# Zero-padded contraction in three softmax attentions, and unread products around the first row products of the last one

## What was changed

The operands of the products get all 128 partitions. Rows 72 to 124 are zero (or hold the page mask in rows 72 to 103), the maxima and the ones move to rows 125 to 127. Row products now contract over 125 rows, key products over 128. GpSimd clears partitions 64 to 127 of each operand buffer before the loads write them: in the norm stages ahead of the first buffer's loads, and inside the attention stage for the two other buffers, whose loads wait for it. In in7 PE gets 12 unread products (128 rows, 512 columns, bf16) at its end, a7 begins with 6 more, ahead of the wait for the queries, and behind each of the first `ORU + 4` row products stands one of 256 columns. Their results are read by nobody.

```diff
-ROWS = PROD_ROWS + PARTS
+MAX_ROW = P - PARTS
+ZERO_FROM = 64
...
+    def zero_rows(self, eng, cleared):
+
+        for half in range(2):
+            eng.wait_ge(self.c.half_stored[half], self.c.half_stores[half])
+        for n in range(1, BUFS):
+            self.c.nc.gpsimd.memset(self.room[n][ZERO_FROM:P, :], 0.0).then_inc(cleared, 1)
+            eng.wait_ge(cleared, n)
...
             ops.second_half(sp)
+            sp.wait_ge(s_zero, 1)
             ops.load(sp, 1, 0)
...
                 if n == 0:
                     ops.load(sp, 1, 1)
+                    sp.wait_ge(s_zero, BUFS - 1)
                     ops.constant_rows(sp)
...
+            pool.wait_ge(s_mask, 2)
+            ops.zero_rows(pool, s_zero)
...
-                nc.tensor.matmul(c.bank(bank)[:, 0:hi - lo], q_buf[g % BUFS][0:PROD_ROWS, at:at + P],
-                                 k_buf[g % BUFS][0:PROD_ROWS, keys:keys + hi - lo], start=True, stop=True).then_inc(s_rs, 1)
+                nc.tensor.matmul(c.bank(bank)[:, 0:hi - lo], q_buf[g % BUFS][0:MAX_ROW, at:at + P],
+                                 k_buf[g % BUFS][0:MAX_ROW, keys:keys + hi - lo], start=True, stop=True).then_inc(s_rs, 1)
...
-                    ins = nc.tensor.matmul(c.bank(KEY_BANK + 2 * (unit % 2) + m)[:, 0:w], k_buf[g % BUFS][0:ROWS, keys:keys + P],
-                                           q_buf[g % BUFS][0:ROWS, at:at + w], start=True, stop=True)
+                    ins = nc.tensor.matmul(c.bank(KEY_BANK + 2 * (unit % 2) + m)[:, 0:w], k_buf[g % BUFS][:, keys:keys + P],
+                                           q_buf[g % BUFS][:, at:at + w], start=True, stop=True)
...
                 ins.then_inc(s_pick, 1)
+            unread_products(c, c.bank(0), 12)
...
+            pool.wait_ge(s_clr, 2)
+            nc.gpsimd.memset(q_buf[ZERO_FROM:P, :].bitcast(F32), 0.0).then_inc(s_clr, 1)
...
                 if u == 0 and g == 0:
+                    unread_products(c, c.bank(OUT_BANK), 6)
                     pe.wait_ge(c.own_loaded[0], OWN_FIRST)
...
-                nc.tensor.matmul(c.bank(ROW_BANK + n % 2), queries[0:PROD_ROWS, g, h, i * P:(i + 1) * P], keys[0:PROD_ROWS, lo // QUARTER:(lo + GRP) // QUARTER, g, :],
+                nc.tensor.matmul(c.bank(ROW_BANK + n % 2), queries[0:MAX_ROW, g, h, i * P:(i + 1) * P], keys[0:MAX_ROW, lo // QUARTER:(lo + GRP) // QUARTER, g, :],
                                  start=True, stop=True).then_inc(s_rs, 1)
+                if n < ORU + 4:
+                    unread_products(c, c.bank(OUT_BANK), 1, GRP // 2)
...
-                    nc.tensor.matmul(bank[:, :, 0:w_], key_tile(g, j), queries[0:ROWS, g, 2 * x:2 * x + 2, OWN - w_:OWN],
+                    nc.tensor.matmul(bank[:, :, 0:w_], key_tile(g, j), queries[:, g, 2 * x:2 * x + 2, OWN - w_:OWN],
```

More of the change, by code:

```diff
@@ L83, in unread_products, with norm_stage @@
         c.nc.tensor.matmul(bank[:, 0:cols], c.ident_bf, c.own_mask_bf[:, 0:cols], start=True, stop=True)
-def norm_stage(c, name, src, dst, dst_t, rms=False, eps=LN_EPS, gain=None, bias=None, load=None, NT=NT, router=None, residual=None):
+def norm_stage(c, name, src, dst, dst_t, rms=False, eps=LN_EPS, gain=None, bias=None, load=None, NT=NT, router=None, residual=None, cleared=None):
     nc = c.nc
@@ L102, in _ @@
         def _(pool):
+            if cleared is not None:
+                nc.gpsimd.memset(cleared[ZERO_FROM:P, :], 0.0)
             if residual is not None:
@@ L188, in _, with twice_normed_stage @@
                 unread_products(c, c.bank(SPARE_BANK), 3)
-def twice_normed_stage(c, name, src, once, twice, twice_t, eps_again, gain=None, bias=None, load=None, arrived=None):
+def twice_normed_stage(c, name, src, once, twice, twice_t, eps_again, gain=None, bias=None, load=None, arrived=None, cleared=None):
     nc = c.nc
@@ L197, in twice_normed_stage @@
     by_act = [t for t in range(NT) if t % TG == TG - 1]
-    with c.stage(name, "dve var_ready std_ready var_again_ready std_again_ready scale_ready shift_ready tile_normed tile_normed_act transposed copied once_done") as (block, sems):
-        s_dve, s_var, s_std, s_var2, s_std2, s_rs, s_sh, s_tile, s_tile_a, s_tr, s_cp, s_once = sems
+    with c.stage(name, "dve var_ready std_ready var_again_ready std_again_ready scale_ready shift_ready tile_normed tile_normed_act transposed copied once_done room_cleared") as (block, sems):
+        s_dve, s_var, s_std, s_var2, s_std2, s_rs, s_sh, s_tile, s_tile_a, s_tr, s_cp, s_once, s_clr = sems
         @block.sync
@@ L203, in _ @@
             c.clear(sp)
+            if cleared is not None:
+                sp.wait_ge(s_clr, 1)
             if load is not None:
@@ L208, in _ @@
         def _(pool):
+            if cleared is not None:
+                nc.gpsimd.memset(cleared[ZERO_FROM:P, :], 0.0).then_inc(s_clr, 1)
+                pool.wait_ge(s_clr, 1)
             if once is not None:
@@ L1230, with __init__ @@
     LOADS = 16 * 2 * PARTS
-    def __init__(self, c, q_buf, k_buf, ones, pages):
+    def __init__(self, c, room, q_buf, k_buf, ones, pages):
+        self.room = room
         self.c, self.q_buf, self.k_buf, self.ones, self.pages = c, q_buf, k_buf, ones, pages
-        self.max_row = PROD_ROWS if pages is None else PROD_ROWS + PAGES
         self.once = 16 if pages is None else 16 + 16 * 4
@@ L1247, in load_ones @@
     def load_ones(self, eng, n):
-        eng.dma_start(self.k_buf[n][self.max_row:self.max_row + PARTS, :].rearrange("p (a b) -> p a b", b=P),
+        eng.dma_start(self.k_buf[n][MAX_ROW:P, :].rearrange("p (a b) -> p a b", b=P),
                       self.ones.unsqueeze(1).to_broadcast([PARTS, HG * NTB, P])).then_inc(self.c.loaded[2 * n], 16)
@@ L1291, in attention_stage @@
     max_rows = [small_bf[0:PARTS * N, P * (i + 1):P * (i + 2)] for i in range(2)]
-    q_buf, k_buf, MAX_ROW, ROWS = ops.q_buf, ops.k_buf, ops.max_row, ops.max_row + PARTS
+    q_buf, k_buf = ops.q_buf, ops.k_buf
     order = attention_order()
@@ L1301, in attention_stage @@
     names = ("key_scores row_scores max_ready exp_ready values_added half_copied sums_turned normalised "
-             "maxima_split maxima_turned maxima_copied rows_set_even rows_set_odd values_ready recip_ready mask_ready dve")
+             "maxima_split maxima_turned maxima_copied rows_set_even rows_set_odd values_ready recip_ready mask_ready rows_cleared dve")
     with c.stage(name, names) as (block, sems):
-        s_ks, s_rs, s_max, s_exp, s_pv, s_half, s_turn, s_norm, s_split, s_mt, s_mc, *s_rows, s_v, s_rec, s_mask, s_dve = sems
+        s_ks, s_rs, s_max, s_exp, s_pv, s_half, s_turn, s_norm, s_split, s_mt, s_mc, *s_rows, s_v, s_rec, s_mask, s_zero, s_dve = sems
         def row_number(n, u):
@@ L1622, in _ @@
             act.wait_ge(c.own_stored[1], OWN_STORES)
+            act.wait_ge(s_clr, 3)
             load_own_queries(act, [0], c.dram_own_q, q_buf, c.own_loaded[0])
@@ L1694, in own_attention_stage @@
     keys = k_buf.rearrange("p (b g t) -> p b g t", b=SHARE, g=NGROUPS)
-    key_tile = lambda g, j: keys[0:ROWS, j // 2, g, j % 2 * P:(j % 2 + 1) * P]
+    key_tile = lambda g, j: keys[:, j // 2, g, j % 2 * P:(j % 2 + 1) * P]
     names = "row_scores max_ready key_scores exp_ready values_added sums_copied sums_turned normalised maxima_split maxima_turned maxima_copied rows_set_even rows_set_odd dve"
@@ L1713, in _ @@
                 for part in range(PARTS):
-                    dst = queries[PROD_ROWS + part:PROD_ROWS + part + 1, g, :, :].rearrange("p h (i t) -> p (h i) t", t=P)
+                    dst = queries[MAX_ROW + part:MAX_ROW + part + 1, g, :, :].rearrange("p h (i t) -> p (h i) t", t=P)
                     sp.dma_start(dst, max_rows[g % 2][part * N:(part + 1) * N, :]).then_inc(s_rows[g % 2], 16)
@@ L2559, in softmax_attention @@
         pages = [c.spare[0:PAGES, i * SEQ // 2:(i + 1) * SEQ // 2].bitcast(BF16) for i in range(2)] if by_page else None
-        ops = Operands(c, [x[:, 0:HG * SEQ // 2].bitcast(BF16) for x in operand], [x[:, HG * SEQ // 2:].bitcast(BF16) for x in operand],
+        ops = Operands(c, operand, [x[:, 0:HG * SEQ // 2].bitcast(BF16) for x in operand], [x[:, HG * SEQ // 2:].bitcast(BF16) for x in operand],
                        c.ones_bf, pages)
@@ L2609, in run_sublayers @@
     w = c.weights(4)
-    norm_stage(c, "n4", c.x, c.a, c.ht, load=arrival(c, 4, c.load_weights(5)))
+    first_operand = c.regions[0][:, REGIONS[0] - HG * SEQ:]
+    norm_stage(c, "n4", c.x, c.a, c.ht, load=arrival(c, 4, c.load_weights(5)), cleared=first_operand)
     def inputs(*places):
@@ L2623, in run_sublayers @@
     w = c.weights(6)
-    norm_stage(c, "n6", c.x, c.a, c.ht, load=arrival(c, 6, c.load_weights(7)))
+    norm_stage(c, "n6", c.x, c.a, c.ht, load=arrival(c, 6, c.load_weights(7)), cleared=first_operand)
     def inputs(*places):
@@ L2636, in load_ones @@
         arrival(c, 7)(sp)
-        sp.dma_start(k_buf[PROD_ROWS:ROWS, :].rearrange("p (a b) -> p a b", b=P),
```

(4 more changed lines are left out.)

## The program it belongs to

```python
def attention(q, k, v, mask):            # 16 heads of 8 features, all tokens of a sequence
    scores = q @ k.T / sqrt(8)           # f32
    scores = where(mask, scores, -inf)   # by page of 32 tokens, causal, causal
    p = softmax(scores, axis=-1)         # less the row's maximum, exp, over the row's sum
    return p @ v
```

## Where the time went without the edit

| | us |
|---|---|
| time before, median of 3 runs | 1305.31 (1296.24 to 1306.95) |
| the profiled execution: span of its slowest core, core 3 | 1298.1 |
| spans of the eight cores in it | 1272.1 to 1298.1 |
| PE busy | 1033.7 (80%) |
| DVE busy | 812.4 (63%) |
| ACT busy | 498.2 (38%) |
| POOL busy | 305.4 (24%) |

### One profiled run, no edit

One profiled execution on the slowest core, in us unless ns is written; L12 is line 12 of the kernel. 1 busy time (PEld: TensorE's weight loads), 2 busy tenths in 40 slices (PEclk: granted clock), 3 DMA queues, 4 the chain that ended last, 5 costly groups with the idle time before them and its releaser, 6 DMA issues. The chain is left out here.

```text
span 1298.1 us, 15329 instructions; the slowest of 8 cores (1272.1 to 1298.1 us)
## 1 busy us (share of the span) xinstructions
PE 1033.7 (80%) x4992; PEld 497.9 (38%) x4992; DVE 812.4 (63%) x2068; ACT 498.2 (38%) x724; POOL 305.4 (24%) x208
## 2 busy tenths in 40 slices
PE   3847557677767779988958999799994899976978
PEld 2212223222525343444622333466661334332336
DVE  4899898988577563624548886422236789455514
ACT  3835133322310433433321567543432356631343
POOL 0077488888000631410050000000002000020000
PEclk9868789989757989777866899899995689985558
DMA  2345437663400100001063110000024210001000
GB/s 79 105 144 153 140 131 210 194 198 126 161 1 1 36 1 0 1 1 46 17 205 84 39 38 2 9 1 1 1 104 132 49 35 5 2 1 50 2 1 5
DMA packets 26543, 81.46 MB, mean 63 GB/s; under 512 B 5705, under 2 KB 11337, under 8 KB 25625
## 3 DMA queue, kind: packets, MB, share of 16 engines
q1 hardware_dynamic: 25937, 80.15, 20.1%
q10 hardware_dynamic: 528, 0.34, 0.1%
HBM read 74.58 MB, written 3.93 MB: 60 GB/s over the span
## 5 line engine op out<-in xcount | busy, mean ns | idle before, releaser
L684 DVE TENSOR_TENSOR_SCAN scratch<-psum,scratch 128x1024 f32<-128x1024 f32 x64 | 144.9, 2280 | 3.1 <-POOL scratch L605 2.3
L550 ACT ACTIVATE psum<-weights,small 128x1024 f32<-128x1024 f32 x64 | 71.4, 1118 | 164.5 <-DVE scratch L684 164.5
L1440 ACT ACTIVATE scratch<-psum 128x1024 f32<-128x1024 f32 (+1 forms) x96 | 88.4, 953 | 95.9 <-PE psum L1397 63.7
L2343 DVE SCALAR_TENSOR_TENSOR x_stream<-psum,expert_weights,x_stream 128x128 f32<-128x128 f32 x192 | 54.1, 344 | 103.8 <-PE psum L2255 92.4
L427 PE MATMUL psum<-products,constants 128*128 128x512 f32 x176 | 98.5, 692 | 19.5 <-DVE products L692 19.4
L2255 PEld LDWEIGHTS psum<-weights,scratch 128*128 128x128 f32 x832 | 104.4, 200 | 22.1 <-issue 16.6
L2255 PE MATMUL psum<-weights,scratch 128*128 128x128 f32 x832 | 108.3, 286 | 1.6 <-DVE expert_weights L2176 0.5
L1466 DVE TENSOR_REDUCE small<-psum 128x1 f32<-128x512 f32 x128 | 84.8, 686 | 18.9 <-PE psum L1376 17.7
L2300 ACT ACTIVATE scratch<-psum,weights 128x512 f32<-128x512 f32 x80 | 55.0, 687 | 94.5 <-PE psum L2240 94.5
L1376 PE MATMUL psum<-weights 72*128 72x512 bf16 (+3 forms) x192 | 65.8, 397 | 31.8 <-PEq L68 14.0
L2240 PE MATMUL psum<-scratch,weights 128*128 128x512 f32 (+1 forms) x192 | 78.5, 559 | 4.1 <-ACTq L2286 2.5
(11 more groups left out here) (382 smaller groups left out, 1912.3 us busy)
## 6 DMA issues: line engine op xcount, KB each, us to landing
normed<-bc_rows SPq DMA_DIRECT2D x43, 512.0 KB, 5.3
normed_again<-bc_rows SPq DMA_DIRECT2D x31, 512.0 KB, 5.3
normed_t<-bc_rows SPq DMA_DIRECT2D x10, 512.0 KB, 6.4
weights<-in_retention SPq DMA_DIRECT2D x1, 5066.5 KB, 16.8
weights<-in_wide_experts SPq DMA_DIRECT2D x1, 4193.0 KB, 17.1
weights<-in_gated_layer SPq DMA_DIRECT2D x1, 3868.5 KB, 12.3
weights<-k_parts SPq DMA_DIRECT2D x24, 96.0 KB
weights<-q_parts SPq DMA_DIRECT2D x24, 96.0 KB
```

Of the source, the lines that this page charges most:

```text
L550: nc.scalar.activation(decay[m % 2], delta[b][:, k, :], ACT.Exp, scale=neg_a[:, k, n:n + 1]).then_inc(s_dec, 1)
L684: nc.vector.tensor_tensor_scan(state[:, m % DEPTH, :], decay[m % 2], inp[:, m % DEPTH, :], 0.0, ALU.mult, ALU.add).then_inc(s_st, 1)
L1440: nc.scalar.activation(room_of(n, t)[:, 2 * pair:2 * pair + 2, 0:w], c.psum[:, first:first + 2, 0:w], ACT.Exp, scale=SCORE_SCALE).then_inc ...
L2343: ins = nc.vector.scalar_tensor_tensor(out=d, in0=bank[:, t * P:(t + 1) * P], scalar=c.cw_flat[:, bass.ds(g * TG * NE + t * NE + e, 1)], i ...
```

## A guess before measuring

PE at 1.2 GHz was taken to bound the last attention; gains of 22 us there and 16 in the full attentions, 38 cut to 30, less 1 to 3 of costs, gave 1277 us, between 1255 and 1308 8 times in 10.

## On the chip

The edit saved 2.7% of the run time.

The changed kernel took 1270.77 us (median of 4 runs, 1264.64 to 1273.9), before it 1306.13 us (4 runs). The ratio, 0.9732 with a 95% interval from 0.9669 to 0.9796 (faster by 2.0 to 3.3%), leaves out one run of before, 1335.64 us, in which one die ran at a lower clock than the other. The profiled execution's span fell from 1298.1 to 1266.3 us on the slowest core, and the median of the eight cores' spans from 1282.8 to 1259.9 us. The cores' mean clocks lay between 0.825 and 0.849 before and lie between 0.877 and 0.885 now. Of the profile's 40 slices five stood at 0.5 before: one at 357 to 389 us, ahead of the attentions, one at the start of the second full attention, and three, from 1168 to 1266 us, around the last attention. After the change two do, the first of these and one at the start of the first full attention. PE is busy for 979.1 us where it was 1033.7, with more products to do.

What follows compares the result with a forecast made beforehand.

Steps and rivals of the forecast that it cites:

- Busy time alone does not lift the clock.: Last attention: PE busy 70.0 of 76 us stays at clock 0.50, while full attentions later hold 1.00 with the same product kinds.
- Filled rows and unread products: Attentions: expected to lift PE's clock, which busy time alone does not; the trace of before cannot prove it.
- 22 us in the last attention, 76 to 54.: Last attention: PE's 70.0 us become about 44 at the higher clock; with DVE at 38 us, some 54 instead of 76.
- hops: Last attention: named without a size of its own, beside DVE's 38 us, in the expected some 54 us.
- 16 us in the two full attentions.: Full attentions' stretches of 56 and 68 us shrink to little more than DVE's 45 us: some 8 us each.
- the clock rises at once: Full attentions: condition for their gain of some 8 us each, 16 together.
- cut from 38 to 30 us: Summed gain of the attentions, 38 us, taken as 30 since part of each start stays at 1.2 GHz.
- 1 to 3 us of costs.: GpSimd's clears ahead of the second group's loads, partly hidden, and 18 unread products, some in PE's wait for queries: 1 to 3 us.

## Looking back

### Why the prediction was right, and where it missed

The measured 1270.77 us lies in the forecast range, 6 us under the forecast 1277, and the cause is the forecast one: PE bounded the last attention at the lower of its two clocks, and the change brought the higher one there. The main cause of the gain is that products, above all key products, contract over all 128 rows. With the padding alone the kernel took 1273.14 us against 1296.33 us before (0.9824, 0.9761 to 0.9887) and the last attention 58.45 us against 74.90; with the clears alone, products as before, the last attention took 74.90 us and the kernel 1301.11 us. These two differ in the number of rows that the products contract over, and with it in the place of six rows of maxima and ones, which was not varied by itself. With the key products alone over 128 rows and the row products back at 72 the last attention still took 57.55 us and the kernel 1274.04 us.

**"Busy time alone does not lift the clock."** Right, and now shown from both sides. In the kernel before and in the one with only the unread products, PE is busy 4.00 of 4 us for stretch after stretch with products of 72 and 75 rows, at 0.50 (1.2 GHz). Products over 128 rows ran there too, those with V (32 columns of output) and the mask's, and did not lift it. With 128-row key products it stands at 1.00 (2.4 GHz) within 4 to 8 us of the first of them. Filled rows with PE less busy did not lift it either: in the padded kernel without unread products, row products over 125 rows kept PE busy 2.6 to 3.4 of 4 us and stayed at 0.50. The Trainium skill, "TensorE: Matmul & The Clock Gate", section "What's actually happening", says that the gate follows how busy PE has been recently, and its table gives the higher clock after a short sustained busy time. By that rule the last attention would have been at 2.4 GHz before the change already, near the 57.10 us that it takes now, and the change would have gained nothing there. The trace does not agree: 58 us busy of 60 us at 0.50. The measurement decides.

**"Filled rows and unread products" raise it.** Half of this step failed. The filled rows do it; the 18 unread products ahead of the last attention and those behind its first row products, run alone, left the last attention at 74.30 us (74.90 before) and the kernel at 1.0022 of before. They raised the clock to 1.00 for about 8 us, among row products where DVE was near its limit and PE's speed mattered little, and it fell again before the part that PE bounds. On top of the padding they are worth 1.35 us in the last attention (58.45 to 57.10), nearly all of it among the first row products; behind them both kernels took 42.8 us.

**22 us in the last attention, 76 to 54.** Measured 17.8 us, 74.9 to 57.1; the forecast's 76 us took in a microsecond ahead of the first product. PE's busy time came out near the forecast: 45.7 us on the slowest core where 44 were forecast, 4.4 us of it in unread products. What was mis-sized is how much of PE's saving turns into time. The first part, row products alone, is held by DVE (busy 14.1 of 15.4 us before, 13.4 of 14.3 us after): PE's saving there is worth 1.1 us. In the rest PE had been busy 57.9 of 59.5 us and is now busy 36.3 of 42.3 us: 21.6 us of work less, 17.2 us of time less. PE waits 4.1 us there for the DMA that brings each step's maxima into the queries' rows, where it had waited 0.9 us, and 2.4 us for ACT, and in the last 8 us the clock is 0.57 again. The forecast put all of this into "hops", some 10 us for the whole attention; without the unread products PE left 15 us of it unused.

**16 us in the two full attentions.** Measured 12.2 us: 4.15 in the first and 8.05 in the second. The condition that the prediction named, that the clock rises at once, does not hold, as its own cut from 38 to 30 us allowed: over the first 56 us the clock is 0.75 and 0.74 on average, and stretches of 4 us in both stay at 0.50, one with DVE busy 4.00 of 4 us, one with PE waiting 1.0 us for the maxima's rows. The prediction gave both attentions the same 8 us. The first already had key products of 107 rows, the second of 75, and with the key products alone filled to 128 they gained 2.5 and 7.65 us. That the missing rows make this difference is argued and not shown, as the two also differ in their masks.

**1 to 3 us of costs.** Not contradicted: the clears alone made the kernel 1.0028 of before (0.9997 to 1.0059), so a cost between nothing and 8 us, and the unread products alone 1.0022 (0.9989 to 1.0055). The part that stands out of the scatter is 2.2 us in the stretch ahead of the second full attention. It was expected from loads that wait for GpSimd; 1.0 us of it is a VectorE instruction in the norm ahead (last section), and the cause of the rest was not found.

**Size in all.** By stretches the attentions gave 30.0 us, just what the forecast had for them after its cut from 38. The measured medians differ by 35.4 us, which is more than the stretches account for: the median of the eight cores' spans fell by 22.9 us (1.8%), the slowest core's by 31.8 us. The slowest core of the profiled execution before was 9 us behind the next one and had the lowest clock, 0.825. In the later session, with 19 runs of before, the padding alone is worth 1.8%; the full change was measured at 2.7% (2.0 to 3.3%) against 3 runs of before. The 1.35 us of the unread products don't bridge the two. The intervals overlap, and no run here compares both in one session, so the true size, some 2 to 3%, stays open. The sum itself was in part luck. The forecast took 8 us off for starts at the lower clock; that accounts for the 3.8 us by which the two full attentions stayed under their 16, while the 4.2 us by which the last one stayed under its 22 came mostly from waits that the forecast had set too low.

### What to carry to other kernels

Where PE is busy all the time at a granted clock of 0.50, look at how many rows its products contract over before looking for gaps. Padding the contraction with zeros cost a 512-column bf16 product nothing (608 ns over 72 and over 125 rows at the lower clock, 383 ns over 75 and 386 ns over 125 at the higher one) and gave back over a quarter of the time of the stretch that PE bounded (59.5 to 42.8 us). How many rows are needed was not tried: 72, 75, 107, 125 and 128 are the heights that ran. The unread products here, run alone, raised the clock only for work that did not keep it up and that PE did not bound; run such products alone before keeping them.

### What the runs showed of the hardware

A clock that is up can stay up with fewer rows: before the change, the second full attention ran at 1.00 with 72- and 75-row products from 1050 to 1146 us, once it had got there, and the last attention never got there with products of the same heights.

```profile
1050.00:1146.00 96.00, 92.95 (x740) 39.10 (x739) 62.56 (x218) 62.45 (x87) 0.40 (x1) 1.00 0.05 14
```

What the one mix has that the other lacks was not tried.

GpSimd's clear held VectorE up. In the norm ahead of the second full attention, with the clear beside it (core 5 of the changed kernel; start us, us, engine line op):

```profile
942.10 3.51 POOL L104 MEMSET weights<- 64x4096 f32 x1 [124.21 <-POOLq L68]
...
944.50 1.14 DVE L129 TENSOR_SCALAR small<-small 128x8 f32<-128x8 f32 x1
945.67 0.21 ACT L148 ACTIVATE small<-small 128x8 f32<-128x8 f32 x1 [2.29 <-DVE small L129]
```

and the same instruction in the kernel before (core 6):

```profile
949.76 0.17 DVE L127 TENSOR_SCALAR small<-small 128x8 f32<-128x8 f32 x1
949.96 0.21 ACT L146 ACTIVATE small<-small 128x8 f32<-128x8 f32 x1 [1.32 <-DVE small L127]
```

Eight elements a partition took 1.14 us instead of 0.17, and ended at 945.64 us, when the clear ended (942.10 + 3.51 = 945.61). The norm's chain goes through it, so 1.0 us is lost. It took 1.14 or 1.15 us on all eight cores of each kernel with the clear, and 0.17 us on all eight of each without it. The 1.65 us of batch statistics that ran beside the same clear took 1.65 us in both kernels. The Trainium skill, "SBUF — State Buffer", section "Who interferes with whom", says that VectorE and GpSimd share one pair of SBUF ports, that `tensor_scalar` can enter a mode that takes the pair, and that the one who comes second fully blocks. The trace agrees: the VectorE instruction waited for the whole rest of the clear. A clear placed a few us elsewhere should then save this microsecond; that was not run.
